# Cross-attention in two layers: work moved from VectorE to GpSimd, a shorter end of the normalisation, weights loaded in quarters, and new orders

## What was changed

The product of the output rows with the reciprocals (`normalize`) and their low half (`o_low`) run on GpSimd in place of VectorE. The end of the normalisation has two operations in place of three: `(y - mean) * gamma`, which doesn't need the deviation, then `* rstd + beta`. The weights for `fold_m` are loaded in four pairs of quarters, each with its own semaphore, and TensorE begins each fold from the pieces that are there. The weights of the query, key and value projections are split in steps with a semaphore each, so that the query projection waits for its own alone, and can be placed anywhere. The orders of all engines and of the DMA queue are new; of these only the beginning is shown, the rest being of the same kind.

```diff
-            def fold_m_in():
-                sp.dma_start(st[:, 0:2048], w1q_d).then_inc(w_1, 16)
-                sp.dma_start(st[:, 2048:4096], w1k_d).then_inc(w_1, 16)
+            def fold_m_in(o):
+                cs = slice(512 * o, 512 * (o + 1))
+                sp.dma_start(st[:, 512 * o:512 * (o + 1)], w1q_d[:, cs]).then_inc(w_1[o], 16)
+                sp.dma_start(st[:, 2048 + 512 * o:2048 + 512 * (o + 1)], w1k_d[:, cs]).then_inc(w_1[o], 16)
...
-            fold_m_in()
+            fold_m_in(0)
+            fold_m_in(1)
+            weights_q()
+            fold_m_in(2)
+            x_turned_in(0)
+            norm_in()
+            biases()
+            ctx_turned_in(0)
+            fold_m_in(3)
+            weights_o()
+            weights_k()
+            fold_n_in()
             weights_v()
-            weights_k()
-            weights_q()
-            mask_in(0)
-            biases()
-            x_turned_in(0)
...
             def fold_m(t, o0, o1):
                 dst = sc_ps[:, t, :] if t < SC else o_ps[:, :]
-                if t == 0 and o0 == 0:
-                    pe.wait_ge(w_1, 32)
                 for o in range(o0, o1):
+                    pe.wait_ge(w_1[o], 32)
...
-            fold_m(0, 0, 4)
-            fold_m(1, 0, 4)
-            fold_m(2, 0, 4)
+            fold_m(0, 0, 1)
+            fold_m(2, 0, 1)
             fold_m(3, 0, 1)
-            q_part(0, 0, 4)
+            fold_m(1, 0, 1)
             fold_m(3, 1, 2)
+            fold_m(1, 1, 2)
+            fold_m(2, 1, 2)
+            fold_m(0, 1, 2)
+            fold_m(3, 2, 3)
+            fold_m(0, 2, 3)
+            fold_m(1, 2, 3)
+            q_part(0, 0, 2)
...
             def centre(b):
-                dve.wait_ge(rstd_ok, b + 1)
                 dve.wait_ge(mv_ok, b + 1)
-                V.tensor_scalar(y[:, :], y[:, :], mv[:, 0:1], rstd[:, 0:1], ALU.subtract, ALU.mult).then_inc(xc_ok, 1)
-
-            def gain(b):
+                if b == 0:
+                    dve.wait_ge(w_s, 64)
+                V.scalar_tensor_tensor(y[:, :], y[:, :], mv[:, 0:1], gamma_b[:, :], ALU.subtract, ALU.mult).then_inc(xc_ok, 1)
+
+            def shift(b):
                 p = b % 2
                 dve.wait_ge(xc_ok, b + 1)
-                if b == 0:
-                    dve.wait_ge(w_s, 64)
+                dve.wait_ge(rstd_ok, b + 1)
...
-                V.tensor_tensor(x1[p][:, :], y[:, :], gamma_b[:, :], ALU.mult).then_inc(xg_ok, 1)
-
-            def shift(b):
-                p = b % 2
-                dve.wait_ge(xg_ok, b + 1)
-                V.tensor_tensor(x1[p][:, :], x1[p][:, :], beta_b[:, :], ALU.add).then_inc(x1_ok, 1)
...
+                V.scalar_tensor_tensor(x1[p][:, :], y[:, :], rstd[:, 0:1], beta_b[:, :], ALU.mult, ALU.add).then_inc(x1_ok, 1)
...
+            def normalize(b):
+                pool.wait_ge(ot_in, 16 * (b + 1))
+                pool.wait_ge(rb_in, 16 * (b + 1))
+                G.tensor_tensor(r_b, o_l[:, :].bitcast(F32), r_b, ALU.mult).then_inc(on_ok, 1)
+
+            def o_low(b):
+                pool.wait_ge(oh_ok, b + 1)
+                G.tensor_tensor(o_l[:, :], r_b, o_h[:, :].bitcast(F32), ALU.subtract).then_inc(ol_ok, 1)
...
-            add_mask(13, 4)
             residual_bias(12)
             c_low(15)
+            normalize(12)
+            add_mask(13, 4)
             add_mask(13, 5)
             add_mask(13, 6)
+            o_low(12)
             add_mask(13, 7)
             variance(12)
             deviation(12)
```

More of the change, by code:

```diff
@@ L112, in build @@
         o_dr = nc.dram_tensor("o_dr", (2, KVH * 32, JL), F32, kind="Internal").ap()
-        w_q, w_k, w_v, w_b, w_1, w_s, w_o, w_2 = (sem(n) for n in ("w_q", "w_k", "w_v", "w_b", "w_1", "w_s", "w_o", "w_2"))
-        wh_ok, wl_ok, zero_ok, half_ok, bvb_ok = (sem(n) for n in ("wh_ok", "wl_ok", "zero_ok", "half_ok", "bvb_ok"))
+        w_q, w_k, w_v, w_b, w_s, w_o, w_2 = (sem(n) for n in ("w_q", "w_k", "w_v", "w_b", "w_s", "w_o", "w_2"))
+        w_1 = [sem(f"w_1{o}") for o in range(KT)]
+        wh_ok, wl_ok = ({n: sem(f"w{n}{s}_ok") for n in "qkv"} for s in "hl")
+        zero_ok, half_ok, bvb_ok = (sem(n) for n in ("zero_ok", "half_ok", "bvb_ok"))
         woh_ok, wol_ok, bo_mm, bo_ok = (sem(n) for n in ("woh_ok", "wol_ok", "bo_mm", "bo_ok"))
@@ L256, in residual_in @@
             def residual_in(b):
-                wait(sp, xg_ok, b)
+                wait(sp, x1_ok, b)
                 sp.dma_start(y[:, :], x_d[b, :, :]).then_inc(xn_in, 16)
@@ L412, in _ @@
                 rows_out(i - 1, 1)
[L413 to L417, removed]
+                stacks_in(i + 1, 1, 0, 2)
                 residual_in(i - 1)
                 result_out(i - 3)
+                maxima_in(i, 1)
+                sums_in(i - 1)
+            mask_in(14)
+            rows_in(11)
+            reciprocals_out(11)
+            reciprocals_in(11)
+            stacks_in(13, 1, 2, 4)
+            ctx_turned_in(15)
+            queries_out(14)
+            rows_out(12, 0)
             x_turned_in(15)
-            reciprocals_out(11)
-            late_keys_in(11)
             mask_turned_in(13)
[L425 to L429, removed]
             maxima_in(13, 0)
             keys_out(14)
-            mask_in(14)
-            rows_out(12, 0)
+            late_keys_in(11)
             stacks_in(14, 0, 0, 2)
@@ L436, in _ @@
             rows_out(12, 1)
-            stacks_in(14, 1, 0, 2)
[L438 to L444, removed]
+            sums_in(12)
+            rows_in(12)
+            maxima_in(13, 1)
+            mask_in(15)
+            residual_in(12)
+            ctx_in(11)
+            reciprocals_out(12)
+            stacks_in(14, 1, 0, 2)
             reciprocals_in(12)
             stacks_in(14, 1, 2, 4)
-            ctx_in(12)
+            rows_out(13, 0)
             mask_turned_in(14)
+            late_keys_in(12)
             queries_out(15)
-            late_keys_in(12)
             maxima_in(14, 0)
             keys_out(15)
-            rows_out(13, 0)
-            mask_in(15)
+            result_out(10)
             stacks_in(15, 0, 0, 2)
@@ L457, in _ @@
             rows_out(13, 1)
+            ctx_in(12)
+            mask_turned_in(15)
             sums_in(13)
             maxima_in(14, 1)
+            stacks_in(15, 1, 0, 2)
+            reciprocals_out(13)
             rows_in(13)
-            reciprocals_out(13)
-            stacks_in(15, 1, 0, 2)
+            residual_in(13)
             reciprocals_in(13)
             stacks_in(15, 1, 2, 4)
-            mask_turned_in(15)
-            residual_in(13)
+            ctx_in(13)
+            rows_out(14, 0)
             maxima_in(15, 0)
             result_out(11)
-            result_out(12)
[L470 to L480, removed]
+            late_keys_in(13)
+            rows_out(14, 1)
+            sums_in(14)
+            rows_in(14)
+            residual_in(14)
+            maxima_in(15, 1)
+            reciprocals_out(14)
+            late_keys_in(14)
+            reciprocals_in(14)
+            result_out(12)
             rows_out(15, 0)
+            ctx_in(14)
             rows_out(15, 1)
+            sums_in(15)
+            reciprocals_out(15)
             rows_in(15)
             result_out(13)
[L485 to L489, removed]
             reciprocals_in(15)
             ctx_in(15)
+            residual_in(15)
+            late_keys_in(15)
             result_out(14)
@@ L741, in _ @@
+            q_part(0, 0, 2)
+            fold_m(2, 2, 3)
+            q_part(0, 2, 4)
+            fold_m(0, 3, 4)
+            fold_m(1, 3, 4)
             turn_q(0)
-            fold_m(3, 2, 3)
-            bias_row(0, 1)
+            fold_m(2, 3, 4)
+            bias_row(0, 3)
             k_part(0, 0, 1)
[L745 to L748, removed]
             bias_row(3, 4)
+            k_part(0, 1, 3)
+            bias_row(4, 5)
@@ L776, in _ @@
+            fold_n(3, 1, 2)
             turn_q(1)
-            heads(0, 8, 9)
-            fold_n(3, 1, 2)
-            heads(0, 9, 11)
+            heads(0, 8, 10)
             fold_n(3, 2, 3)
+            heads(0, 10, 11)
+            k_part(1, 0, 1)
             heads(0, 11, 12)
-            k_part(1, 0, 1)
+            k_part(1, 1, 2)
             heads(0, 12, 13)
-            k_part(1, 1, 2)
+            k_part(1, 2, 3)
             heads(0, 13, 14)
-            k_part(1, 2, 3)
+            k_part(1, 3, 4)
@@ L832, in _ @@
             k_part(2, 0, 1)
+            heads(1, 12, 13)
+            k_part(2, 1, 2)
             scores(0, 6, 1, 3)
-            heads(1, 12, 14)
-            k_part(2, 1, 2)
+            heads(1, 13, 15)
+            k_part(2, 2, 3)
             scores(0, 6, 0, 1)
-            k_part(2, 2, 3)
-            heads(1, 14, 15)
             k_part(2, 3, 4)
-            heads(1, 15, 16)
+            heads(1, 15, 17)
             scores(0, 7, 1, 3)
+            turn_maxima(1, 0)
+            heads(1, 17, 18)
@@ L842, in _ @@
             scores(0, 7, 0, 1)
```

(251 more changed lines are left out.)

1057 lines of the change are left out of this document (494 added, 563 removed).

## The program it belongs to

```python
q = x @ Wq + bq; k = ctx @ Wk + bk; v = ctx @ Wv + bv        # layer 0, 32 / 8 / 8 heads of 16
attn = softmax(q @ k.T / 4 + mask)
x = (attn @ v) @ Wo + bo + x
mu = mean(x); var = var(x)
x = (x - mu) * rsqrt(var + 1e-6) * gamma + beta
q1 = x @ w_q.T; k1 = ctx @ w_k.T; v1 = ctx @ w_v.T           # layer 1, one head of 512
probs = softmax(q1 @ k1.T / sqrt(512))
out = x + alpha * (probs @ v1) @ w_o.T
```

## Where the time went without the edit

| what | before |
|---|---|
| median of 3 runs | 739.95 us |
| the profiled execution: its time, its span | 737.84 us, 736.1 us |
| TensorE busy | 669.4 us, 91% |
| VectorE, ScalarE, GpSimd busy | 70%, 53%, 50% |
| VectorE: product with the reciprocals, L1482, 16 times | 24.2 us |
| VectorE: low half of the output rows, L1486, 16 times | 10.4 us |
| VectorE: centre L1525, gain L1534, shift L1539, 16 times each | 8.7, 11.1, 14.5 us |
| GpSimd: mask addition L2327, 128 times | 249.5 us |

### Profiler output for the unedited kernel

How to read it: one execution, slowest core, us unless ns; L and a number is a source line. 1 busy time by engine, 2 the same in 40 slices (tenths; PEclk the granted TensorE clock), 3 DMA queues, 4 the chain that set the end, 5 groups by cost and what they waited for, 6 DMA issues and landing times.

```text
span 736.1 us, 11738 instructions
## 1 busy us (share of the span) xinstructions
PE 669.4 (91%) x3658; PEld 462.2 (63%) x3658; DVE 512.7 (70%) x1467; ACT 393.5 (53%) x589; POOL 369.4 (50%) x225
## 2 busy tenths in 40 slices
PE   5998998989999999999989999999999989897756
PEld 2556656666676767776758677676767656563434
DVE  1258879778696869786857778696978778754120
ACT  2324766645566656666655656475666636564100
POOL 3454766545556564646455565556555534554000
PEclk9999999999999999999999999999999989999987
DMA  7696685755768685858493758678687644541500
GB/s 285 254 145 132 158 128 174 148 155 133 151 148 202 139 188 118 219 124 196 134 194 116 195 127 205 144 172 177 134 198 160 140 141 82 97 151 47 170 9 12
DMA packets 60856, 110.51 MB, mean 150 GB/s; under 512 B 11661, under 2 KB 50125, under 8 KB 60026
## 3 DMA queue, kind: packets, MB, share of 16 engines
q1 hardware_dynamic: 60794, 109.76, 63.2%
HBM read 86.79 MB, written 22.52 MB: 149 GB/s over the span
## 4 chain that ended last, share of the span: by engine, by line
PE 49%; DMA 23%; DVE 9%; issue 8%; SPq 7%; POOL 2%; ACT 1%; POOLq 0%; DVEq 0%; ACTq 0%
PE mx_ps L543 7%; PE work L505 6%; PE work L507 5%; PE work L506 5%; DMA qs<-mt_l 5%; PE work L626 5%; PE o_ps L559 5%; DMA late<-r_dr 4%; DMA r_dr<-rden 4%; DMA o_dr<-o_s 3%; PE work L616 3%; DMA k_dr<-k_l 3%; DVE mx_ps L1439 2%; DVE late L1482 2%; PE sc_ps L526 2%
## 5 line engine op out<-in xcount | busy, mean ns | idle before, releaser
L1439 DVE CUSTOM_DVE_ANT_0 mx_ps<-mx_ps,mask_n 100x361 f32<-100x361 f32 x512 | 270.2, 544 | 90.7 <-PE mx_ps L543 87.9
L2327 POOL TENSOR_TENSOR pr<-pr,mask_t 128x800 f32<-128x800 f32 x128 | 249.5, 1962 | 162.8 <-ACT pr L1912 162.6
L543 PE MATMUL mx_ps<-ks,qs 96*100 96x362 f32 x512 | 182.9, 379 | 12.9 <-DVE mx L1439 9.7
L1912 ACT ACTIVATE pr<-sc_ps 128x800 f32<-128x800 f32 x128 | 106.9, 835 | 106.1 <-PE sc_ps L531 59.7
L1918 ACT ACTIVATE pr<-pr 128x1200 f32<-128x1200 f32 x128 | 152.1, 1203 | 12.0 <-POOL pr L2327 7.2
L543 PEld LDWEIGHTS mx_ps<-ks,qs 96*100 96x100 f32 x512 | 85.2, 168 | 50.5 <-DVE mx L1439 25.8
L1425 DVE TENSOR_TENSOR pr<-sc_ps,mask_t 128x400 f32<-128x400 f32 x128 | 73.0, 571 | 17.5 <-PE sc_ps L526 10.6
L559 PE MATMUL o_ps<-pr,va 128*32 128x400 f32 (+1 forms) x768 | 72.7, 512 | 3.4 <-ACT pr L1918 3.4
L1439 DVE DVE_READ_ACCUMULATOR2_ANT mx<- 100x1 f32 x512 | 72.1, 141 | 0.0
L626 PE MATMUL work<-n_w,late 128*100 128x512 f32 x128 | 69.4, 635 | 1.5 <-ACT late L1984 1.4
L2339 POOL TENSOR_TENSOR c_l<-cT,c_h 128x1448 fp32r<-128x1448 f32 x16 | 53.6, 3350 | 29.7 <-ACT c_h L1939 29.7
(11 more groups left out here) (121 smaller groups left out, 1149.3 us busy)
## 6 DMA issues: line engine op xcount, KB each, us to landing
qs<-q_dr SPq DMA_DIRECT2D x128, 100.0 KB, 4.8
late<-in_ctx SPq DMA_DIRECT2D x16, 768.0 KB, 4.7
cT<-in_ctxT SPq DMA_DIRECT2D x16, 724.0 KB, 5.9
ks<-k_dr SPq DMA_DIRECT2D x128, 90.5 KB, 4.4
late<-in_ctxT SPq DMA_DIRECT2D x16, 724.0 KB, 5.2
o_dr<-o_s SPq DMA_DIRECT2D x32, 200.0 KB, 3.7
xT<-in_xT SPq DMA_DIRECT2D x16, 200.0 KB, 3.2
y<-in_x SPq DMA_DIRECT2D x16, 200.0 KB
```

What stands on the lines that cost most here:

```text
L543: nc.tensor.matmul(mx_ps[0:L, n % 2, 0:SP2], qs[p][0:TERMS, g, L * j:L * (j + 1)], ks[p][0:TERMS, g, 0:SP2], start=True, stop=True).then_i ...
L1439: V.tensor_tensor_reduce(out=src, in0=src, in1=mask_n[p][:, :], scale=1.0, scalar=-3.0e38, op0=ALU.add, op1=ALU.max, accum_out=mx[p][:, n: ...
L1912: A.activation(pr[:, g % 4, 1:3, :], sc_ps[:, 1:3, 0:JL], ACT.Copy).then_inc(sc_cp, 1)
L2327: G.tensor_tensor(t, t, mask_t[p][:, 1:3, :].unsqueeze(2).to_broadcast([P, 2, J, L]), ALU.add).then_inc(sc_pool, 1)
```

## Forecast, written ahead of the run

TensorE was taken to bound the body, so the change could only take its idle time: 739.95 - 4.5 (start) - 2.6 (end) - 3 (body) = 729.85 us, predicted as 730 us, range 720 to 741 us.

## On the chip

The kernel now needs 4.5% less time.

The kernel after takes 705.91 us (median of 4 runs, 705.10 to 708.54); the kernel before took 740.6 us beside it. The ratio is 0.955, with a 95% interval of 0.9487 to 0.9612: 4.5% faster, outside the predicted range.

A forecast was written before the change was run, and what follows sets the result against it.

The forecast's parts named there:

- The start: TensorE's idle start: with fold weights in quarters, folds begin at about 4 us instead of 8.19 us; credited 4.5 us.
- The serial end: Last two batches, serial chains: after the standard deviation one VectorE operation remains of three; 1.3 us a batch, 2.6 us.
- VectorE's own relief: VectorE in the body: sheds roughly 47 us over the kernel, less about 22 us for the new combined operations.
- the body's 3 us: TensorE's idle time in the body: 3 us credited for VectorE's lost operations and new orders, little of it waiting for VectorE.
- The rival to my forecast: GpSimd's in-order queue: late reciprocals delay mask additions, exponentials, value products; 1 us a batch, about 746 us; no separate chance.

## Looking back

### Why the prediction was right in part and wrong in size

The direction was right: faster by over 1% was forecast. 730 us with a range of 720 to 741 us was wrong; the kernel takes 705.91 us.

**The start was forecast at 4.5 us, from weights loaded in quarters; the mechanism was right, the size in part luck.** TensorE's first fold came at 4.93 us in place of 8.19 us, where about 4 us had been estimated. The first maximum product moved from 48.67 to 44.30 us, 4.4 us. But 48.67 us is the latest of five traces with the old start, 45.79 to 48.67 us, against 44.30 to 44.70 us in three with the new one. So the gain lies between 1.1 and 4.4 us.

**The serial end was forecast at 2.6 us, 1.3 us for each of two batches from a shorter normalisation; the total agreed by luck.** From a mark in batch 15 to the end the profile has 2.65 us less, but two traces with the new kernel's orders at the end differ by 7.4 us there (98.31 and 90.92 us). Of this 7.3 us are busy time of TensorE, at mean granted clocks of 0.87 and 0.95. The normalisation gives 0.6 us a batch, half of its term: in the last batch, from GpSimd's first operation after the moments to TensorE's first product on the result, it was 2.96 us (703.13 to 706.09) and is 2.33 us (671.69 to 674.02). The timeline after shows what was missed:

```profile
671.64 0.75 DVE L1510 SCALAR_TENSOR_TENSOR y<-y,mv,gamma_b 100x512 f32<-100x512 f32 x1
671.69 0.78 POOL L2307 TENSOR_SCALAR ve<-mv 100x1 f32<-100x1 f32 x1 [3.02 <-DVE mv L1504]
...
673.21 0.75 DVE L1518 SCALAR_TENSOR_TENSOR x<-y,rstd,beta_b 100x512 f32<-100x512 f32 x1 [0.82 <-POOL rstd L2313]
```

The small GpSimd operation, 0.22 us before, takes 0.78 us, because the VectorE operation now placed beside it reads two inputs from SBUF and GpSimd can't go on until it is done: it ends at 672.47 us, the VectorE operation at 672.39 us. Over all 16 batches the means are 0.22 and 0.75 us. The two don't overlap as supposed. VectorE's own relief was smaller than forecast too. The product, the low half and the three old operations of the normalisation took 68.9 us; the two new ones were to take about 22 us for all 32, which leaves the 47 us that were forecast, and take 30.4 us, which leaves 38.5 us. This entered no term of the sum by itself.

**The step that failed is the body's 3 us, "since little of it waits for VectorE".** Only 3 us were credited there to fewer VectorE operations and new orders together. The body gained 25 us (11.9 from batch 1 to 4, 8.3 from 4 to 13, 4.8 from 13 to 15). The main cause of the measured outcome is that two kinds of stall of TensorE went away, each of a few microseconds, in a kernel that TensorE bounds. TensorE's waits for VectorE's maxima fell from 9.7 to 2.2 us and those for the maxima's rows from 10.9 to 2.7 us:

- *VectorE's queue.* The product of the output rows with the reciprocals took 24.2 us for 16 where 16 undisturbed ones take 9.1 us; one took 5.96 us, until three GpSimd operations in a row were over, and TensorE was idle for 4.45 us behind it. With the two operations moved to GpSimd and nothing else changed, TensorE's wait for the maxima fell to 1.2 us. With the product left out and an operation with one SBUF input behind the same waits in its place, all 16 took 0.567 to 0.579 us and the kernel 723.7 us, a ratio of 0.9775 (0.9699 to 0.9850). In the new kernel, with the two operations put back on VectorE, the time was 737.97 us and that wait 16.3 us: the gain was gone.
- *The DMA queue's order.* A load of 768 KB stood just ahead of the rows of maxima that TensorE needs next. Moved to follow the reciprocals' load, with nothing else changed in the old kernel, it gave 718.06 us, a ratio of 0.9685 (0.9618 to 0.9751). Moved back in the new kernel it gave 753.95 us, 1.0246 (1.0168 to 1.0324) of the old kernel's time, with 30.8 us of waits for these rows.

The Trainium skill's page "SBUF — State Buffer", section "Who interferes with whom", states that a VectorE instruction with two SBUF inputs contends with a GpSimd instruction that reads SBUF, and that the one that comes second is blocked until the first has finished. The kernel with the one-input operation and the GpSimd operation of 0.78 us agree. The 5.96 us span goes beyond a single operation: VectorE was held through three of GpSimd's, so a bound by the longest of them (3.33 us) would have been too low here.

Three readings of the old profile misled me. TensorE's waits for VectorE's maxima and for the maxima's rows were 9.7 and 10.9 us in the profile, and I credited 3 us for all of the body. A wait of TensorE can also cost more than its length: in the 4.45 us of idle time the granted clock fell to 0.50, and it stayed there until 597 us, 5 us after work began again. And the waits for the maxima's rows, 0.2 to 2.6 us each, came once in each of the nine batches from 4 to 13. The mean of a VectorE group, 1510 ns beside 649 ns for a group of the same shape, was in the profile, and I took the product for plain work to be removed. And I dismissed the new orders as a whole, though the chain of waits put 5% of the span on the maxima's rows alone, the largest share of any transfer.

**The rival to my forecast, GpSimd's queue held by late reciprocals, is real, but the new orders avoid most of its cost.** With the two operations moved to GpSimd under the old orders, its queue waited 65.4 us for the reciprocals and ScalarE 30.1 us for GpSimd, and the kernel took 734.75 us, a ratio of 0.9891 (0.9802 to 0.9980). With that and the earlier load together it took 714.08 us, 0.9701 (0.9624 to 0.9778), no better than the load alone: the stretch of the last batches took 106.40 us where the new kernel has 98.31 us, part of it by a lower clock. In the new kernel GpSimd waits only 27.3 us for the reciprocals, and ScalarE 6.6 us for GpSimd. So in the new kernel both the move and the place of the load are needed: with either one taken back the whole gain is gone. Under the old orders the load's place alone gives 3% and the move alone 1%.

What stays open: the shares of the two causes don't add, so no single figure is given to either; what gives the rest of the 11.9 us from batch 1 to 4, of which the move alone gives 5.6 us under the old orders; how much of the 32 us lost with the operations back on VectorE is due to orders made without them; and why the new kernel takes 38.3 us a batch in its repeated part (344.54 us for 9) where the old one with its context rows loaded earlier takes 37.6 us (337.95 us for 9). Of these 6.6 us, 4.0 are idle time of TensorE (5.0 and 1.0 us), whose cause was not looked for by a run.

### What to carry to other kernels

Where one engine bounds the kernel, look up each kind of its waits, those of a microsecond or less too where they come in every batch, and undo what causes them, however small the sum: mark one event of each batch and compare the distances between marks. Put large loads behind the small transfers that the bounding engine needs next; one line of the DMA order was worth 3% in the old kernel, and about 7% in the new one (1.0246 against 0.955 of the old time). Where a VectorE operation with two SBUF inputs is longer than others of its shape, as 5.96 us against 0.57 us here, look for GpSimd's work beside it. Moving it to GpSimd pays only if what it waits for is there by the time that GpSimd's queue reaches it.

### What the runs showed of the hardware that was not expected

- A VectorE operation with two SBUF inputs was held through three GpSimd operations one after the other, 5.96 us for a work of 0.57 us; with one SBUF input, none of 16 went over 0.579 us.
- The block acts the other way too: a GpSimd operation on 100x1 elements went from 0.22 to 0.78 us (means of 16: 0.22 and 0.75 us) beside a VectorE operation with two SBUF inputs.
- A transfer of 6.2 KB issued 1.9 us after a load of 768 KB on the same queue landed after 6.0 and 8.1 us, and after 2.7 us in a place without such a load ahead of it.
- TensorE was idle from 648.04 to 651.25 us in a stretch with further gaps. Its granted clock was 1.00 until 650 us and 0.50 from 651 to 662 us, and the value products took 4.23 us in place of 2.2 us.
